# A transformer sandwich on eight cores: the outputs of two attentions turned together by a 128x36 picking matrix

## The chip, the cores and the metric

The kernel runs on the eight NeuronCores of one Trainium2 chip. All cores run one program; each has its own batch row of 512 tokens by 128 features, and no core waits for another. The time is the device time, in microseconds, of the slowest core. Below, PE is the tensor engine (PEld its weight loads), DVE the vector engine, ACT the scalar engine, POOL the GpSimd engine, SP the engine that issues most DMAs.

## What is computed

Four blocks follow each other, each of the form x + layernorm(block(layernorm(x))). The change lies in the third, an attention with 16 heads of width 8 and two sets of keys:

```python
scores   = einsum('bhqd,bhkd->bhqk', q, k)  / SCALE
out_std  = einsum('bhqk,bhkd->bhqd', softmax(scores), v)
scores_p = einsum('bhqd,bhkd->bhqk', q, kp) / SCALE
out_p    = einsum('bhqk,bhkd->bhqd', softmax(scores_p), v)
out      = alpha * out_std + (1.0 - alpha) * out_p
return out.transpose(0, 2, 1, 3).reshape(B, T, C) @ W_O.T
```

The blocks around it are a linear attention with batch statistics (first), a mixture of 16 experts (second), and two layers of local attention with a feed-forward part (fourth).

## The kernel before, in words

The blocks run one after the other on each core, since each needs the rows that the one before leaves. Every engine has its own instruction list, in the order of the code; semaphores tie the lists together.

The 16-head attention works in groups of four heads (G = 4 groups), and for each group first the standard, then the primed attention. That makes 8 steps s, with g = s // 2 the group and a = s % 2 the attention. A step is spread over 8 bodies k of one loop that PE, ACT and DVE each run (s = k // 8 - 1, r = k % 8). In a body PE makes two tiles of scores for the row maxima (L1338), two tiles of scores for the exponentials of an earlier step (L1364), and weighs values with exponentials (`weigh`, L1376). DVE takes a maximum over each maxima tile (`maxima`, L977), ACT the exponentials (L638). At r = 0 PE turns the maxima into the next scores (`turn_maxima`, L1345 and L1348, after two filler matmuls, `stir`, L1202); at some bodies it projects the next heads (L1326) and DVE finishes the projection (`parts`, L966).

`weigh` collects a step in PSUM bank 6: partition 32j + c holds, for head j of the group, value column c (c < 8) and in c = 8 the sum of the exponentials; 23 of 32 partitions of each head are not used. At r = 4 ACT copies the bank into oT (L659), one buffer of 128x512. At r = 7 PE turns oT into bank 7 with four transposes of 128x128 (`turn_output`, L1385), which gives 16 blocks of 32 columns (token tile t, head j). DVE then makes the reciprocal of the 16 sums (L985), multiplies the 16x8 values by it and by alpha or 1 - alpha (L987), and after the second attention of a group adds the two (L993) into att, which lies in o_rows. Bank 7 is shared: `turn_maxima`, `project_heads` and `turn_output` each wait first for the reader of the one before (the variable `free` in PE's loop; after a turned output it is s_onrm, which DVE raises behind L987).

The last step ends the loop: weigh, copy, turn, DVE's output, then eight fillers on PE while DVE finishes, and PE turns the rows of att (L1195) for the output projection (L1427).

POOL builds constants far ahead: among others alpha and 1 - alpha in alpha_sb (L481), after which it raises c_heads, on which PE's and DVE's attention parts wait. `small`, a table of 128x81 floats, comes by the first DMA of ACT's queue.

Of the kernel before, what the change touches and what calls it, by code (L numbers as in the profile page):

```python
# [20 lines left out]
ALU = mybir.AluOpType  # L21
# [8 lines left out]
P = 128  # L30
B, N, D = 8, 512, 128
T = N // P
# [10 lines left out]

HEADS, HD = 16, 8
G = HEADS // 4

LAYERS, LH, LD = 2, 8, 64
INNER = LH * LD
PAIRS = LH // 2
# [6 lines left out]
def build(nc, x, wl0, gb, bp, gate, ew_a, ew_u, ew_d, wl1, alpha, wqkv, qks, wo, lngb, fw1, fb1, fw2, fb2,  # L56
          c_mat, c_sel, c_band, c_small, c_rot, out):
    ctx = ExitStack()
    with ctx:
        def sb(name, shape, dt=F32):  # L60
            return ctx.enter_context(nc.sbuf_tensor(name, shape, dt))
# [5 lines left out]
        ps = ctx.enter_context(nc.psum_tensor("ps", [P, 8, 512], F32))  # L67
# [26 lines left out]
        alpha_sb = sb("alpha_sb", [P, 2])  # L94
# [9 lines left out]
        ident, shift, carry, blocks = (mats[:, i, :] for i in range(4))  # L104
# [2 lines left out]
        sel = sb("sel", [3 * EXPERTS, 8, P], BF16)  # L107
        band_f = part(3 * 4 * N, 2, BACK + P)
        band = sb("band", [P, 2, BACK + P], BF16)
        small = sb("small", [P, 81])  # L110
        half_neg = small[:, 0:16]
        ident_r = sb("ident_r", [P, P], F32R)
        calm = sb("calm", [P, N], BF16)
        iota = small[:, 16:32]
        one_at_hd, zero = small[:, 48:80], small[:, 80:81]
        one = small[:, 17:18]
        q_low, k_low, kp_low, k_one, kp_one = (small[:, 32 + i:33 + i] for i in range(5))
        rot_in = part(3 * 4 * N + 384, 4, T, LD)
        rot = sb("rot", [P, LAYERS, 4, T, LD])
# [57 lines left out]
        v_aug = sb("v_aug", [P, T, HEADS, 32])  # L177
        mx = sb("mx", [P, 2, T, P], F32R)
        prob = part(0, 3, 4, N)
        oT = sb("oT", [P, N])  # L180
        rec = sb("rec", [P, T * 4])
        o_nrm = sb("o_nrm", [P, 2, T * 4, HD])
        att = o_rows

# [19 lines left out]
        l_rec = sb("l_rec", [P, LH])  # L204
        l_p = sb("l_p", [P, LH, 2 * P])
        l_pT = part(7168, 2, 2, 2, P)
        l_oT = oT[:, :].rearrange("p (a n) -> p a n", a=PAIRS)

        s_small = signal("s_small")

# [67 lines left out]
        s_oT = signal("s_oT")  # L278
        s_ops = signal("s_ops")
        s_onrm = signal("s_onrm")  # L280
# [157 lines left out]
        def _(pool):  # L438
# [7 lines left out]
            for c in range(CHUNKS):  # L446
                r = slice(c * CHUNK, (c + 1) * CHUNK)
# [29 lines left out]
            for i in range(3):  # L477
                for r in range(3):
                    pool.tensor_copy(waug[:, i, :, :, r, :],
                                     w1_in[:, i, :].rearrange("p (g j d) -> p g j d", g=G, d=HD))  # L480
            pool.tensor_scalar(alpha_sb[:, 1:2], alpha_sb[:, 0:1], -1.0, 1.0, ALU.mult, ALU.add)  # L481
            pool.drain().then_inc(c_heads, 1)

            def rstd(k, m=T):
# [56 lines left out]
            for l, n in timetable():  # L541
                if 0 <= n - 1 < ALL_PAIRS:
                    norm_probs(l, n - 1)
                t = tile_in(n, PROJECT + 2)
# [15 lines left out]
        def _(act):  # L560
# [86 lines left out]
            for k in range(BODIES):  # L647
                e, s, r = k - EXP_AFTER, k // STEP - 1, k % STEP
                if 0 <= e < EXPS:
                    exps(e)  # L650
                if r == 0 and 0 <= s < STEPS:
                    shifts(s)
                if k in PROJECT_IN:
                    rounded(PROJECT_IN[k])
                if r == 4 and s >= 1:
                    act.wait_ge(s_pv, 8 * s)
                    if s >= 2:
                        act.wait_ge(s_ops, s - 1)
                    act.copy(oT[:, :], ps[:, 6, :]).then_inc(s_oT, 1)  # L659
            columns(2, xT[:, :])  # L660


# [127 lines left out]
        def _(dve):  # L790
# [186 lines left out]
                dve.tensor_reduce(mx[:, s % 2, qt, c:c + 1], ps[:, 3 + n % 3, :], AX.X, ALU.max,  # L977
                                  negate=True).then_inc(s_amax, 1)

            def output(s):  # L980

                g, a = divmod(s, 2)
                dve.wait_ge(s_ops, s + 1)
                o = ps[:, 7, :].rearrange("p (u c) -> p u c", c=32)
                dve.reciprocal(rec[:, :], o[:, :, HD])  # L985
                dve.drain()
                dve.scalar_tensor_tensor(o_nrm[:, a, :, :], o[:, :, 0:HD], alpha_sb[:, a:a + 1],  # L987
                                         rec[:, :].unsqueeze(2).to_broadcast([P, T * 4, HD]), ALU.mult, ALU.mult)\
                    .then_inc(s_onrm, 1)
                dve.drain()  # L990
                if a == 1:
                    first, second = (o_nrm[:, i, :, :].rearrange("p (t j) d -> p t (j d)", t=T) for i in range(2))
                    dve.tensor_tensor(att[:, :, 32 * g:32 * g + 32], first, second, ALU.add)  # L993

            dve.wait_ge(c_heads, 1)
            for i in range(2):
# [1 line left out]
            for k in range(BODIES):  # L998
                s, r = k // STEP - 1, k % STEP
                if k < EXPS:  # L1000
                    maxima(2 * k)
                    maxima(2 * k + 1)
                if k - 1 in PROJECT_IN:
                    parts(PROJECT_IN[k - 1])
                if r == 7 and s >= 1:
                    output(s - 1)
            rows_ready(T)
            dve.wait_ge(s_lout, 1)
            residual_norm(3, ps[:, 1, :].rearrange("p (t d) -> p t d", t=T), xb, o_rows, xc, y, s_var, s_rstd, s_rows)
# [179 lines left out]
        def _(pe):  # L1189
# [188 lines left out]
                                     skip_group_check=True)  # L1378
                last.then_inc(s_pv, 1)

            def turn_output(s):

                pe.wait_ge(s_oT, s + 1)
                for t in range(T):
                    last = pe.transpose(ps[:, 7, t * P:(t + 1) * P], oT[:, t * P:(t + 1) * P], ident)  # L1385
                last.then_inc(s_ops, 1)

            for i in range(2):
# [8 lines left out]
            for k in range(BODIES):  # L1397
                e, s, r = k - EXP_AFTER, k // STEP - 1, k % STEP
                for i in range(2):
                    if k < EXPS:  # L1400
                        scores_for_maxima(2 * k + i)
                    if 0 <= e < EXPS:
                        scores_for_exps(2 * e + i)
                if e < 3:
                    stir(6, 3)
                if k > EXPS and e < EXPS:
                    stir(5, 2)
                if 3 <= e < EXPS + 3:
                    weigh((e - 3) // 2, (e - 3) % 2)
                if r == 0 and 0 <= s < STEPS:  # L1410
                    pe.wait_ge(*free)
                    turn_maxima(s)
                    free = (s_shift, s + 1)
                if k in PROJECT_IN:
                    pe.wait_ge(*free)
                    project_heads(PROJECT_IN[k])
                    free = (s_part, PROJECT_IN[k] + 1)
                if r == 7 and s >= 1:
                    pe.wait_ge(*free)
                    turn_output(s - 1)  # L1420
                    free = (s_onrm, s)
            stir(2, 8)
            turn_rows(2, att)
            stir(2, 2)
# [218 lines left out]
def constants():  # L1643

    mats = np.zeros((P, 4, P), np.float32)
    mats[:, 0] = np.eye(P)
    mats[:, 1] = np.eye(P, k=1)
    mats[P - 1, 2, 0] = 1.0
    mats[:, 3] = np.kron(np.eye(HEADS), np.ones((HD, HD))) * HD ** -0.5
    sel = np.zeros((3 * EXPERTS, 8, P), np.float32)  # L1650
    for e in range(EXPERTS):
        sel[e::EXPERTS, e // 2, HID_E * (e % 2):HID_E * (e % 2) + HID_E] = 1.0
    q, c = np.arange(P)[:, None], np.arange(BACK + P)[None, :]
    band = np.repeat(np.where((q <= c) & (c <= q + BACK), 0.0, NEG)[:, None, :], 2, axis=1)
    small = np.zeros((P, 81), np.float32)
    small[:, 48 + HD] = 1.0
    small[:, 0:16] = -0.5
    small[:, 16:32] = np.arange(16)
    r = np.arange(P) % 32

    small[:, 32] = np.where((r >= 16) & (r < 24), -1.0, 0.0)
    for i in range(2):
        small[:, 33 + i] = np.where((r >= 8) & (r < 16), -1.0, 0.0) + (r == 24 + i)
        small[:, 35 + i] = r == 24 + i
    return [mats, sel, band.astype(np.float32), small, rotary_tables()]
# [56 lines left out]
```

## Time and profile before

| what | value |
|---|---|
| runs shown, us | 390.37, 388.47, 372.6 (median 388.47) |
| profiled execution, us | 372.97 |
| its span on the slowest core (core 7), us | 371.2 |
| spans of all cores, us | 368.0 to 371.2 |
| PE busy, share of the span | 88% |
| DVE, ACT, POOL busy | 65%, 55%, 28% |

The profile is one execution. The span is the time from the first to the last instruction of the slowest core; the 1.8 us between it and 372.97 lie around the program. A busy share is a mean over blocks of different nature, so what a change is worth has to be read in the stage where it lies.

### The profile page before, as it was taken

To read this page: it belongs to the slowest core of one execution; us is meant where nothing else is said; L and a number is where in the kernel's file an instruction comes from. 1 tells how busy PE (TensorE), PEld (TensorE's weight loads), DVE (VectorE), ACT (ScalarE), POOL (GpSimd) and SP (SyncE) were. 2 spreads that over 40 slices of the span, in tenths; PEclk is the share of its full clock that TensorE was granted. 3 is DMA by queue.
4 is the path that set the end of the run, shared out by engine and by line. 5 is a ranking of instruction groups with operands and counts; after the bars stand their busy time and mean duration, and the time that the engine had idled before them with its cause. 6 is when DMAs were issued, how large, how long until landed. Compare 5 with 4: busy or idle time off the path is not lost.

```text
span 371.2 us, 6025 instructions; the slowest of 8 cores (368.0 to 371.2 us)
## 1 busy us (share of the span) xinstructions
PE 326.7 (88%) x2136; PEld 183.5 (49%) x2136; DVE 239.7 (65%) x668; ACT 204.4 (55%) x451; POOL 103.1 (28%) x120
## 2 busy tenths in 40 slices
PE   0698889989999999999999988989988878999883
PEld 0484445534334434434433343657776545777642
DVE  3832753386887887887890067988552889757334
ACT  1443042102177787787787503788883468977511
POOL 1622249081000000000000022766440266654110
PEclk9999999998999999999999999999999999999988
DMA  6994000000000000000000000000000000000000
GB/s 149 339 309 163 0 1 3 1 0 2 0 0 2 1 2 2 0 3 0 2 2 0 2 1 0 2 1 3 0 2 0 2 2 0 2 0 2 2 16 14
DMA packets 4526, 9.54 MB, mean 26 GB/s; under 512 B 1248, under 2 KB 2656, under 8 KB 4368
## 3 DMA queue, kind: packets, MB, share of 16 engines
q1 hardware_dynamic: 4064, 8.58, 7.5%
q10 hardware_dynamic: 432, 0.57, 0.6%
q8 instruction: 17, 0.28, 0.3%
q14 instruction: 13, 0.11, 0.1%
HBM read 8.89 MB, written 0.26 MB: 25 GB/s over the span
## 4 chain that ended last, share of the span: by engine, by line
PE 60%; DVE 15%; issue 9%; DVEq 4%; ACT 4%; POOL 4%; POOLq 2%; DMA 1%; ACTq 0%
PE ps L1376 9%; PE ps L1338 7%; PE ps L1202 5%; PE ps L1364 4%; PE ps L1326 4%; PE ps L1501 3%; PE ps L1514 3%; PE ps L1480 3%; PE ps L1286 3%; PE ps L1451 3%; PE ps L1554 2%; PE ps L1299 2%; PE ps L1528 2%; POOLq L450 2%; DVEq L1065 1%
## 5 line engine op out<-in xcount | busy, mean ns | idle before, releaser
L977 DVE TENSOR_REDUCE mx<-ps 128x1 fp32r<-128x512 f32 x128 | 81.1, 685 | 15.5 <-PE ps L1338 15.3
L638 ACT ACTIVATE arena<-ps 128x512 f32<-128x512 f32 x128 | 69.7, 597 | 17.1 <-PE ps L1364 15.3
L1202 PE MATMUL ps<-calm 128*128 128x512 bf16 x210 | 56.1, 388 | 0.7 <-DVE ln_ve L801 0.7
L488 POOL TENSOR_TENSOR ln_rs<-ln_ve,small 128x2 f32<-128x2 f32 (+1 forms) x10 | 8.3, 826 | 172.5 <-DVE ln_ve L801 143.6
L1376 PE MATMUL ps<-arena,v_aug 128*32 128x256 f32 x512 | 40.3, 390 | 2.9 <-ACT oT L659 2.9
L1338 PE MATMUL ps<-kk,q_max 32*128 32x512 f32 x128 | 34.6, 494 | 0.2 <-DVE mx L977 0.2
L739 ACT ACTIVATE l_p<-ps,l_nb,l_sc 128x192 f32<-128x192 f32 (+1 forms) x64 | 31.8, 508 | 5.4 <-DVE l_nb L1111 5.3
L536 POOL TENSOR_TENSOR l_p<-l_p,l_rec 128x384 f32<-128x384 f32 (+1 forms) x32 | 25.1, 785 | 33.3 <-DVE l_rec L1117 33.2
L1202 PEld LDWEIGHTS ps<-calm 128*128 128x128 bf16 x210 | 18.5, 101 | 28.1 <-issue 12.0
L519 POOL TENSOR_TENSOR rn<-ssq,small 128x8 f32<-128x8 f32 x16 | 26.1, 1639 | 20.9 <-DVE ssq L1067 20.9
L1451 PE MATMUL ps<-wqkv_sb,hT 128*128 128x512 f32 x48 | 25.0, 605 | 4.8 <-DVE wa_sb L1082 2.4
L1364 PE MATMUL ps<-q_exp,kk 32*128 32x512 f32 x128 | 28.0, 407 | 0.0
L1338 PEld LDWEIGHTS ps<-kk,q_max 32*128 32x128 f32 x128 | 13.6, 181 | 27.3 <-DVE mx L977 21.8
L725 ACT COPY arena<-ps 128x512 f32<-128x512 f32 x32 | 18.9, 590 | 14.2 <-PE ps L1501 13.9
L1480 PE MATMUL ps<-arena 128*128 128x192 f32 (+1 forms) x128 | 25.1, 319 | 0.0
L1480 PEld LDWEIGHTS ps<-arena 128*128 128x128 f32 x128 | 20.2, 190 | 6.2 <-issue 5.5
L1514 PE MATMUL ps<-arena 128*64 128x128 f32 x224 | 19.5, 287 | 4.1 <-ACT arena L725 3.1
L1376 PEld LDWEIGHTS ps<-arena,v_aug 128*32 128x32 f32 x512 | 10.5, 108 | 25.0 <-issue 13.2
L1109 DVE TENSOR_REDUCE l_mx<-ps 128x2 f32<-128x384 f32 (+1 forms) x32 | 16.7, 521 | 9.2 <-PE ps L1484 9.1
L1501 PE MATMUL ps<-mats,l_p 128*128 128x128 f32 x112 | 18.9, 286 | 2.8 <-POOL l_p L536 2.3
L1514 PEld LDWEIGHTS ps<-arena 128*64 128x64 f32 x224 | 11.8, 136 | 12.4 <-issue 6.4
L1501 PEld LDWEIGHTS ps<-mats,l_p 128*128 128x128 f32 x112 | 11.8, 140 | 9.0 <-POOL l_p L536 5.7
(234 smaller groups left out, 551.8 us busy)
## 6 DMA issues: line engine op xcount, KB each, us to landing
arena<-x SPq DMA_DIRECT2D x4, 448.0 KB, 10.8
wqkv_sb<-wqkv SPq DMA_DIRECT2D x1, 1536.0 KB, 13.6
fw_sb<-fw SPq DMA_DIRECT2D x1, 682.0 KB, 14.0
wa_sb<-ew_a SPq DMA_DIRECT2D x1, 640.0 KB, 8.7
wd_sb<-ew_d SPq DMA_DIRECT2D x1, 640.0 KB, 10.7
arena<-c_rot SPq DMA_DIRECT2D x1, 512.0 KB, 10.1
wo_sb<-wo SPq DMA_DIRECT2D x1, 512.0 KB, 14.6
fw_sb<-fw SPq DMA_DIRECT2D x1, 384.0 KB, 14.6
```

The costliest lines, as they stand in the source:

```text
L519: pool.tensor_tensor(rn[:, t, c, :], ssq[:, c, :], half_neg[:, 0:LH], ALU.pow)\
L638: act.activation(prob[:, w % 3, 2 * jp + i, :], ps[:, exp_bank(m), :], ACT.Exp, scale=HD ** -0.5).then_inc(s_exp, 1)
L739: last = act.activation(l_p[:, h, lo:2 * P], ps[:, 3 + a % 2, o + lo - BACK:o + BACK + P], ACT.Exp, bias=l_nb[:, h:h + 1], scale=l_sc[:, t ...
L977: dve.tensor_reduce(mx[:, s % 2, qt, c:c + 1], ps[:, 3 + n % 3, :], AX.X, ALU.max, negate=True).then_inc(s_amax, 1)
L1202: pe.matmul(ps[:, bank, :], calm[:, 0:P], calm[:, :], start=True, stop=True)
L1338: pe.matmul(ps[:, 3 + n % 3, :], q_max[r, g % 2, qt * P:(qt + 1) * P], kk[r, g % 2, a, :], start=True, stop=True).then_inc(s_aps, 1)
L1364: pe.matmul(ps[:, exp_bank(m), :], kk[r, g % 2, a, kt * P:(kt + 1) * P], q_exp[r, a, :], start=True, stop=True).then_inc(s_sps, 1)
L1376: last = pe.matmul(ps[32 * j:32 * j + 32, 6, half], v_aug[:, kt, 4 * (s // 2) + j, :], prob[:, w % 3, j, half], start=(kt == 0 and h == 0) ...
L1451: pe.matmul(ps[:, c, :], hT[:, t * P:(t + 1) * P], wqkv_sb[:, l, c, :], start=True, stop=True).then_inc(l_qkv, 1)
L1480: pe.matmul(ps[:, bank, o + lo:o + BACK + P], q_bd[:, 2 * a + e, t * P:(t + 1) * P], kT[:, a, t * P - BACK + lo:(t + 1) * P], start=(e == ...
L1501: last = pe.transpose(ps[:, 5 + a % 2, o:o + P], l_p[:, 2 * a + e, k * P:(k + 1) * P], ident)
L1514: last = pe.matmul(ps[64 * e:64 * e + 64, 7, a * P:(a + 1) * P], v_loc[:, t - 1 + k, h * LD:(h + 1) * LD], l_pT[:, a % 2, e, k, :], start= ...
```

## The change

The change turns the outputs of both attentions of a group together, and no longer with plain transposes. oT gets two buffers, one per attention. `turn_output(g)` runs once per group, at r = 7 of the even steps s = 2, 4, 6, 8: for a = 0, 1 and each of the four token tiles it makes a matmul whose stationary operand is the 128x128 tile of oT and whose moving operand is to_out[:, a, :], a 128x36 matrix. Its columns pick, for each of the four heads, the eight value rows times alpha (or 1 - alpha) and the sum row times one. Bank 7 then holds 8 x 36 columns. DVE makes one reciprocal of 32 sums, one product of 128x256, and the addition as before. POOL builds to_out from two patterns in `small`, which grows from 81 to 153 columns.

```diff
+OUT = 4 * (HD + 1)
...
-        small = sb("small", [P, 81])
+        small = sb("small", [P, 81 + 2 * OUT])
...
+        to_value, to_sum = small[:, 81:81 + OUT], small[:, 81 + OUT:81 + 2 * OUT]
+        to_out = sb("to_out", [P, 2, OUT])
...
-        oT = sb("oT", [P, N])
-        rec = sb("rec", [P, T * 4])
+        oT = sb("oT", [P, 2, N])
+        rec = sb("rec", [P, 2 * T * 4])
...
             pool.tensor_scalar(alpha_sb[:, 1:2], alpha_sb[:, 0:1], -1.0, 1.0, ALU.mult, ALU.add)
+            pool.drain()
+            for a in range(2):
+                pool.tensor_scalar(to_out[:, a, :], to_value, alpha_sb[:, a:a + 1], None, ALU.mult)
+            pool.drain()
+            pool.tensor_tensor(to_out[:, :, :], to_out[:, :, :], to_sum.unsqueeze(1).to_broadcast([P, 2, OUT]), ALU.add)
             pool.drain().then_inc(c_heads, 1)
...
                     act.wait_ge(s_pv, 8 * s)
-                    if s >= 2:
-                        act.wait_ge(s_ops, s - 1)
-                    act.copy(oT[:, :], ps[:, 6, :]).then_inc(s_oT, 1)
+                    if s >= 3:
+                        act.wait_ge(s_ops, (s - 1) // 2)
+                    act.copy(oT[:, (s - 1) % 2, :], ps[:, 6, :]).then_inc(s_oT, 1)
...
-            def output(s):
-
-                g, a = divmod(s, 2)
-                dve.wait_ge(s_ops, s + 1)
-                o = ps[:, 7, :].rearrange("p (u c) -> p u c", c=32)
+            def output(g):
+
+                dve.wait_ge(s_ops, g + 1)
+                o = ps[:, 7, 0:2 * T * OUT].rearrange("p (u c) -> p u c", c=HD + 1)
                 dve.reciprocal(rec[:, :], o[:, :, HD])
                 dve.drain()
-                dve.scalar_tensor_tensor(o_nrm[:, a, :, :], o[:, :, 0:HD], alpha_sb[:, a:a + 1],
-                                         rec[:, :].unsqueeze(2).to_broadcast([P, T * 4, HD]), ALU.mult, ALU.mult)\
+                dve.tensor_tensor(o_nrm[:, :, :, :].rearrange("p a u d -> p (a u) d"), o[:, :, 0:HD],
+                                  rec[:, :].unsqueeze(2).to_broadcast([P, 2 * T * 4, HD]), ALU.mult)\
                     .then_inc(s_onrm, 1)
                 dve.drain()
-                if a == 1:
-                    first, second = (o_nrm[:, i, :, :].rearrange("p (t j) d -> p t (j d)", t=T) for i in range(2))
-                    dve.tensor_tensor(att[:, :, 32 * g:32 * g + 32], first, second, ALU.add)
+                first, second = (o_nrm[:, i, :, :].rearrange("p (t j) d -> p t (j d)", t=T) for i in range(2))
+                dve.tensor_tensor(att[:, :, 32 * g:32 * g + 32], first, second, ALU.add)
...
-                if r == 7 and s >= 1:
-                    output(s - 1)
+                if r == 7 and s >= 2 and s % 2 == 0:
+                    output(s // 2 - 1)
...
-            def turn_output(s):
-
-                pe.wait_ge(s_oT, s + 1)
-                for t in range(T):
-                    last = pe.transpose(ps[:, 7, t * P:(t + 1) * P], oT[:, t * P:(t + 1) * P], ident)
+            def turn_output(g):
+
+                pe.wait_ge(s_oT, 2 * g + 2)
+                for a in range(2):
+                    for t in range(T):
+                        o = (T * a + t) * OUT
+                        last = pe.matmul(ps[:, 7, o:o + OUT], oT[:, a, t * P:(t + 1) * P], to_out[:, a, :],
+                                         start=True, stop=True)
                 last.then_inc(s_ops, 1)
...
-                if r == 7 and s >= 1:
+                if r == 7 and s >= 2 and s % 2 == 0:
                     pe.wait_ge(*free)
-                    turn_output(s - 1)
-                    free = (s_onrm, s)
+                    turn_output(s // 2 - 1)
+                    free = (s_onrm, s // 2)
```

## Rows read from the trace of the kernel before

**Rows 1.** Busy time by engine, the profile page (share of span, instructions).

```profile
span 371.2 us, 6025 instructions; the slowest of 8 cores (368.0 to 371.2 us)
PE 326.7 (88%) x2136; PEld 183.5 (49%) x2136; DVE 239.7 (65%) x668; ACT 204.4 (55%) x451; POOL 103.1 (28%) x120
```

**Rows 2.** Busy time by stretch, core 7: the attention's steady part, with PEclk.

```profile
112.00:213.00 101.00, 97.26 (x814) 41.43 (x815) 70.55 (x121) 75.42 (x140) 0.00 (x0) 1.00 0.01 1
```

**Rows 3.** Chain that ended last, 96 to 245 us: start, us, what.

```profile
206.65 0.59 PE ps L1385 x4
...
212.40 0.63 PE ps L1385 x4
213.03 1.73 PE ps L1202 x8
```

**Rows 4.** Timeline around the first turn: start, us, engine, line, [idle before <-releaser].

```profile
124.03 2.52 DVE L977 TENSOR_REDUCE mx<-ps 128x1 fp32r<-128x512 f32 x4
...
126.00 0.66 PE L1385 MATMUL ps<-mats,oT 128*128 128x128 f32 x4
126.59 0.51 PE L1338 MATMUL ps<-kk,q_max 32*128 32x512 f32 x2
126.70 0.26 DVE L985 RECIPROCAL rec<-ps 128x16 f32<-128x16 f32 x1
127.03 0.35 DVE L987 SCALAR_TENSOR_TENSOR o_nrm<-ps,alpha_sb,rec 128x128 f32<-128x128 f32 x1
127.82 0.11 PEld L1202 LDWEIGHTS ps<-calm 128*128 128x128 bf16 x2 [0.41 <-DVE o_nrm L987]
```

**Rows 5.** Timelines of float32 matmuls with 128x128 weights: 1, 16, 128, 512 moving columns.

```profile
27.75 0.74 PEld L1236 LDWEIGHTS ps<-small,arena 128*128 128x128 f32 x6 [0.71 <-DVE arena L876]
...
45.80 1.06 PE L1277 MATMUL ps<-gate_sb,xT 128*128 128x16 f32 x8 [0.24 <-ACT xT L597]
46.72 1.10 PE L1299 MATMUL ps<-xT,wa_sb 128*128 128x512 f32 x2
...
45.80 0.97 PEld L1277 LDWEIGHTS ps<-gate_sb,xT 128*128 128x128 f32 x8 [0.74 <-ACT xT L597]
...
66.05 1.16 PE L1286 MATMUL ps<-wd_sb,hid 128*128 128x128 f32 x8
67.05 1.02 PE L1299 MATMUL ps<-xT,wa_sb 128*128 128x512 f32 x2
68.01 0.39 PE L1305 MATMUL ps<-disp_T,sel 48*128 48x512 bf16 x1
```

**Rows 6.** DVE's groups by line and shape: busy us, mean ns, idle before.

```profile
L985 DVE RECIPROCAL rec<-ps 128x16 f32<-128x16 f32 x8 | 2.1, 258 | 18.4 <-PE ps L1385 17.7
L1051 DVE TENSOR_TENSOR o_rows<-o_rows,ps 128x256 f32<-128x256 f32 x2 | 0.8, 421 | 1.5 <-PE ps L1563 1.5
```

**Rows 7.** Timeline at the end of the attention: the rows are turned.

```profile
214.56 0.42 PEld L1195 LDWEIGHTS ps<-mats,o_rows 128*128 128x128 f32 x4 [0.31 <-DVEq L906]
```

**Rows 8.** POOL's timeline where the constants are made, then its next wait.

```profile
58.17 0.19 POOL L481 TENSOR_SCALAR alpha_sb<-alpha_sb 128x1 f32<-128x1 f32 x1
...
74.94 1.03 POOL L488 TENSOR_TENSOR ln_rs<-ln_ve,small 128x4 f32<-128x4 f32 x1 [9.34 <-DVE ln_ve L801]
```

**Rows 9.** Start: timeline's first wait on x, GB/s in 40 slices (page), the load of small.

```profile
9.76 1.45 DVE L854 BATCH_NORM_STATS2 r_st<-arena 128x6 f32<-128x128 f32 x7 [0.93 <-DMA arena<-x]
...
GB/s 149 339 309 163 0 1 3 1 0 2 0 0 2 1 2 2 0 3 0 2 2 0 2 1 0 2 1 3 0 2 0 2 2 0 2 0 2 2 16 14
...
small<-c_small ACTq DMA_DIRECT2D x1, 40.5 KB, 4.4
```

**Rows 10.** Spans and granted clock of the dies; stretches of core 7 (columns as rows 2).

```profile
die 0 (median of its cores): 368.7 us, clock 0.995
die 1 (median of its cores): 370.9 us, clock 0.988
...
82.00:84.00 2.00, 2.00 (x3) 0.76 (x3) 1.00 (x3) 0.57 (x1) 2.00 (x5) 0.57 0.00 0
```

More of the change, by code:

```diff
@@ L206, in build @@
         l_pT = part(7168, 2, 2, 2, P)
-        l_oT = oT[:, :].rearrange("p (a n) -> p a n", a=PAIRS)
+        l_oT = oT[:, 0, :].rearrange("p (a n) -> p a n", a=PAIRS)
         s_small = signal("s_small")
@@ L1654, in constants @@
     band = np.repeat(np.where((q <= c) & (c <= q + BACK), 0.0, NEG)[:, None, :], 2, axis=1)
-    small = np.zeros((P, 81), np.float32)
+    small = np.zeros((P, 81 + 2 * OUT), np.float32)
     small[:, 48 + HD] = 1.0
+    for j in range(4):
+        for c in range(HD):
+            small[32 * j + c, 81 + (HD + 1) * j + c] = 1.0
+        small[32 * j + HD, 81 + OUT + (HD + 1) * j + HD] = 1.0
     small[:, 0:16] = -0.5
```

## Prediction

> **What bounds the kernel now.** I read the page first, then the busy time by stretch, then the chain that ended last, then the timeline around one turned output. The page says that PE is the busiest engine by far [rows 1], but that is a mean over four blocks. In the stretch where the change lies, 112 to 213 us, PE is busy for 97.26 of 101.00 us, DVE for 70.55, ACT for 75.42, with PE's clock granted in full [rows 2]. The chain through this stretch is PE work with the turns in it: eight turns of four transposes, of which two stand in the rows, each a link of about 0.6 us [rows 3]. So a microsecond added to PE's list here is a microsecond added to the end, and one saved on DVE or ACT is worth nothing until it releases PE sooner. That is the question for every edit: what does it do to PE's list, and does PE wait longer or less for anything?
>
> **PE's turns, in the loop.** Removed are eight turns. From the start of one to the start of the next matmul is 126.59 - 126.00 = 0.59 us [rows 4], so a group loses 2 x 0.59 = 1.18 us. Added is one turn per group of eight float32 matmuls with 128x128 weights and 36 moving columns. Two things count against it. A transpose here is one instruction (x4 for four token tiles [rows 4]), but an ordinary float32 matmul is two: the four matmuls of the expert gate (L1277, second block), written in the same form (a 128x128 tile of float32 held, a narrow matrix moving), show as x8 [rows 5]. So the new turn is 16 instructions where the old pair of turns was 8. And each has to load 128 columns of weights, however few columns move. The gate's eight instructions with 16 moving columns take 46.72 - 45.80 = 0.92 us from their start to the next line's, 0.115 us each; eight with 128 moving columns take 67.05 - 66.05 = 1.00 us; the six loads with one moving column take 0.74 us and the eight with 16 columns 0.97 us, again 0.115 us per further one [rows 5]. Eight times as many columns cost 0.08 us in eight, so up to 128 columns the load paces the pair. 36 columns lie between 16 and 128 and much nearer to 16: I take 2 x 0.92 = 1.84 us for a turn, with 2 x 1.00 = 2.00 us as the upper bound. That is 1.84 - 1.18 = +0.66 us per group, at most +0.82 us. Three groups lie in the loop: 3 x 0.66 = +1.98 us.
>
> The rows decide here between two statements of one page. The Trainium skill, TensorE: Matmul & The Clock Gate, section Back-to-back issue gap, puts an isolated matmul of up to 64 columns at a floor of about 25 ns from start to start; by that a turn would be 16 x 25 = 400 ns and the four groups would save 4 x (1.18 - 0.40) = 3.1 us. The same page, section LDWEIGHTS, says that a load lasts as long as its stationary operand has columns, over 1.2: for 128 columns 107 ns, so 1.71 us a turn and 4 x 0.53 = 2.1 us lost. The row of the gate, at 115 ns each, sides with the second.
>
> **The last turn and the tail.** The fourth group is turned when nothing else is left, so latency counts. What goes is the turn at 206.65, where PE is filled with fillers and matmuls and the chain is PE: -0.59 us [rows 3]. What grows is the turn at 212.40. Now its result is there 0.63 us after its start; the gate's eight instructions run 1.06 us to the end of the last, so 16 run 1.06 + 8 x 0.115 = 1.98 us: +1.35 us. Then DVE: from 213.03 to 214.56, when PE loads the first rows of att, it takes 1.53 us [rows 3, 7]. Its product grows from 128x128, 0.35 us, to 128x256, for which the nearest row is an addition with one operand in PSUM, 0.42 us: +0.07 us [rows 4, 6]. Its reciprocal goes from 16 to 32 elements; the row is 0.258 us for 16 [rows 6], so the growth lies between nothing (if it is all fixed cost) and 0.26 us (if all goes by elements); I take 0.1 us, nearer to nothing, since a product of eight times as many elements takes only 0.35 us [rows 4]. The eight fillers beside it (1.73 us [rows 3]) end 212.40 + 1.84 + 1.73 = 215.97, the DVE chain at 212.40 + 1.98 + 1.53 + 0.17 = 216.08; so DVE is just the later, and the rows of att are turned 216.08 - 214.56 = 1.52 us later than from the old last turn. Net of the 0.59: +0.93 us.
>
> **DVE's output and the wait for bank 7.** Four reciprocals and four products fall away, the others grow as above; DVE loses about 2 us of work that PE does not wait for. The risk is the wait: behind the turn DVE holds at s_ops, and the next step's maxima are queued behind its output. At the first turn DVE is done with the maxima at 124.03 + 2.52 = 126.55 and takes the reciprocal at 126.70 [rows 4]: with a longer turn it idles about 1.2 us, in which no new scores for maxima are made either, since PE is in the turn. Then PE runs one body and wants bank 7 for the fillers at 127.82, 1.23 us after its turn ended at 126.59 [rows 4]. In the changed kernel the result is there 1.98 - 1.84 = 0.14 us behind the turn's end (from the tail above); with 0.04 us to the reciprocal, 0.26 to 0.52 for it, a gap of 0.07 and 0.42 for the product DVE releases the bank after 0.93 to 1.19 us: hidden, with 0.04 to 0.3 us to spare. The maxima behind it are held up no longer than now, since the addition follows in every second step already. Cost: nothing; if the cover were gone, three waits of the excess. The other four such waits disappear, but PE was busy with its earlier matmuls while its next load waited there, so nothing is won.
>
> **ACT.** It still copies bank 6 eight times. With two buffers its wait for a turn is for one that ended at least four bodies before. Nothing.
>
> **POOL.** Two small products, one addition and two more drains come before c_heads. The small product beside them takes 0.19 us; with the drains I estimate 1 to 1.5 us. POOL then has its fills to do and after them stands idle for 9.34 us until 74.94 [rows 8], and the attention's first projection starts only after the row norm for which POOL waits there. Hidden; without that idle time it would be the 1.5 us.
>
> **The load of `small`.** 40.5 KB become 76.5 KB, by the first transfer of ACT's queue; two more loads on that queue stand behind it. The statistics wait for x at 9.76 while the engines move 149 to 339 GB/s [rows 9]: 36 KB are 0.11 to 0.24 us, if they delay x by their full size, nothing if they fit beside it. I take +0.1 us.
>
> **The sum.** +1.98 + 0.93 + 0.1 = +3.0 us on the profiled execution's 372.97: 376.0 us. With the bounds: at least 4 x 0.66 = 2.6 us (tail hidden by the fillers, start free), at most 3 x 0.82 + 0.93 + 0.16 + 0.16 + 0.24 = 3.95 us: 375.6 to 376.9 us is the case's own range. The median of the three runs shown, 388.47, lies 15.5 us over the profiled execution, which agrees with the third of them (372.6); my forecast is for its level, and the same +3.0 us would stand on the other.
>
> **The rivals.** *A, the moving columns set the pace*: the two 512-column instructions take 68.01 - 67.05 = 0.96 us [rows 5], 0.94 ns a column, so 36 columns would be 34 ns and a turn 0.54 us: 4 x (0.54 - 1.18) = -2.6 us, 370.4 us. For it speaks that the change cuts the columns, which is where long matmuls have their time; against it the 16-column row. Chance 0.08. *B, no change*: the extra PE time falls into slack, 373 us. PE has 3.7 us without work in the stretch [rows 2], where it waits for ACT's copy in the fifth body of a step; but the copy waits for exponentials whose scores PE makes after the turn, so it moves along. Chance 0.08. *C, slower by over 2%*: the weight loads do not run ahead of the matmuls, 36-column matmuls being too short to hide them. In place, the turn; the price per instruction would rise to the whole 1.06 - 7 x 0.115 = 0.26 us that one runs from load to result, a turn to 4.1 us, the sum to 4 x 2.9 = +11.7 us, 385 us. It decides from 2% = 7.5 us on, that is at (1.18 + 7.5 / 4) / 16 = 0.19 us each. The gate's rate speaks against it, though there only eight ran in a row. Chance 0.05. *D, one more stretch at half clock*: at 82 to 84 us this core's granted clock is 0.57, thus largely 1.2 in place of 2.4 GHz; the die of this core has the lower mean clock, 0.988 against 0.995, and is 2.2 us longer than the other [rows 10], which I take as the price of one such stretch. A longer tail, with DVE working and PE waiting, could bring one on behind it: 378.2 us. Against it, the fillers stand in the same place. Chance 0.06. The forecast keeps 0.73.
>
> **Range and chances.** 372.5 to 378.5 us takes in the forecast with its bounds, B and D, and leaves out A and C, 0.13. About 2% is what a measurement of this kernel can tell from no change: 365.5 and 380.4 us. Only C passes it, and a miss of the whole sum: faster 0.02, same 0.91, slower 0.07.
>
> **What would show it.** Right: the new turn's line has 16 matmuls and 16 loads, its loads 0.11 to 0.12 us apart, and the next body's first matmul 1.8 to 2.0 us behind its start; between the first turn's body and the end of the last step the attention is 3 us longer; DVE's product comes at about 0.42 us; the fillers of `turn_maxima` start without delay behind one body; POOL's norm at about 75 us is not later. Wrong: loads 0.03 us apart (A), a longer wait of the fillers for o_nrm (DVE as the bound), 0.19 us and more per load (C), or a clock under 1 after 213 us (D).

## The result, and the profile after

The changed kernel is slower, by more than the noise and by less than 2%: 1.0129 times the time of the kernel before, 95% interval 1.0105 to 1.0153, that is +4.8 us on 372.6. Its two runs of this comparison took 377.46 and 377.64 us, the three of the kernel before 372.33 to 372.84. In its other four runs, 399.09 to 422.62 us (the median of all six is 401.36, for the kernel before 380.65), the granted clock of some cores was held below full for a long part, so from here on I compare times of cores whose mean clock was over 0.96 ("free cores").

Two numbers carry the rest. One is the slowest core's span, which is the time. The other is the stretch from the first maximum (DVE) to the first turn of att's rows (PE), which holds the whole change and little else, read on cores whose clock was full in between. Spans and mean clock of the profiled changed kernel, by core:

```profile
core 0: 375.3 us, clock 0.979
core 1: 372.8 us, clock 0.989
core 2: 373.1 us, clock 0.989
core 3: 373.3 us, clock 0.987
core 4: 372.5 us, clock 0.994
core 5: 375.6 us, clock 0.974
```

Cores 6 and 7 (397.3 and 391.2 us, at 0.902 and 0.916) were held: their granted clock is 0.81 or less from about 51 to 209 us. Four cores lie at 372.5 to 373.3 us; cores 0 and 5 are 2 to 3 us longer at a lower clock. Core 4 stands for the four. Its maxima, its last turn and the rows after it, in DVE's line and the timeline:

```profile
L985 DVE TENSOR_REDUCE mx<-ps x128: 680/684/694, 86.4 to 193.0; 128x1 fp32r<-128x512 f32 x128
...
213.20 1.95 PE L1393 MATMUL ps<-to_out,oT 128*128 128x36 f32 x16 [0.80 <-ACT oT L667]
...
215.18 0.36 DVE L992 RECIPROCAL rec<-ps 128x32 f32<-128x32 f32 x1 [18.80 <-PE ps L1393]
...
215.61 0.42 DVE L994 TENSOR_TENSOR o_nrm<-ps,rec 128x256 f32<-128x256 f32 x1
...
216.71 0.60 PE L1201 MATMUL ps<-mats,o_rows 128*128 128x128 f32 x4
```

The same two ends on core 3 of the kernel before, with its last turn and DVE's two instructions behind it:

```profile
L977 DVE TENSOR_REDUCE mx<-ps x128: 677/681/693, 84.4 to 190.1; 128x1 fp32r<-128x512 f32 x128
...
209.59 0.63 PE L1385 MATMUL ps<-mats,oT 128*128 128x128 f32 x4 [0.80 <-ACT oT L659]
...
210.25 0.26 DVE L985 RECIPROCAL rec<-ps 128x16 f32<-128x16 f32 x1 [5.11 <-PE ps L1385]
210.94 0.35 DVE L987 SCALAR_TENSOR_TENSOR o_nrm<-ps,alpha_sb,rec 128x128 f32<-128x128 f32 x1 [0.43 <-issue]
...
211.78 0.64 PE L1195 MATMUL ps<-mats,o_rows 128*128 128x128 f32 x4
```

So 216.71 - 86.4 = 130.3 us against 211.78 - 84.4 = 127.4 us. On all eight cores of before it is 127.3 to 127.4, on cores 1 to 4 of the changed kernel 130.3: **+2.9 us**. Of this, +1.6 us lie before the last turn (213.20 - 86.4 against 209.59 - 84.4) and +1.3 us from there on. That part of the loss is work in PE's list. The turns themselves are links of the chain on core 4, as they were before [rows 3]:

```profile
138.00 1.91 PE ps L1393 x16
166.73 1.91 PE ps L1393 x16
193.20 1.91 PE ps L1393 x16
213.20 1.95 PE ps L1393 x16
```

Eight links of 0.59 us have become four of 1.91 to 1.95. Around the third turn of core 4 (to set beside [rows 4]; this one lies behind the last maxima):

```profile
193.13 1.86 PEld L1393 LDWEIGHTS ps<-to_out,oT 128*128 128x128 f32 x16 [0.41 <-issue]
193.13 1.98 PE L1393 MATMUL ps<-to_out,oT 128*128 128x36 f32 x16
195.03 0.18 PEld L1370 LDWEIGHTS ps<-q_exp,kk 32*128 32x128 f32 x2
...
195.14 0.36 DVE L992 RECIPROCAL rec<-ps 128x32 f32<-128x32 f32 x1 [1.46 <-PE ps L1393]
...
196.05 0.11 PEld L1208 LDWEIGHTS ps<-calm 128*128 128x128 bf16 x2 [0.44 <-DVE o_nrm L994]
```

195.03 - 193.13 = 1.90 us a turn. The fillers that wait for bank 7 start loading 1.02 us behind the turn, after PE's one body; their load waits 0.44 us for DVE, against 0.41 before [rows 4].

The rest of the loss is in the cores that decide the time. The stretches of cores 0 and 4, with PEclk third from the right, first core 0, with two links of its chain (its second turn, and the fillers behind its last):

```profile
166.28 1.91 PE ps L1393 x16
...
216.23 3.31 PE ps L1208 x8
...
164.00:168.00 4.00, 4.00 (x40) 2.54 (x38) 2.78 (x5) 2.17 (x4) 0.00 (x0) 1.00 0.00 0
168.00:172.00 4.00, 4.00 (x21) 2.04 (x20) 2.27 (x5) 1.09 (x2) 0.00 (x0) 0.57 0.00 2
172.00:176.00 4.00, 4.00 (x32) 1.57 (x30) 2.53 (x4) 3.04 (x6) 0.00 (x0) 1.00 0.00 0
...
216.00:220.00 4.00, 4.00 (x16) 1.93 (x16) 1.07 (x3) 0.00 (x0) 0.00 (x0) 0.57 0.00 0
```

and core 4:

```profile
168.00:172.00 4.00, 3.84 (x36) 2.34 (x36) 2.78 (x6) 1.95 (x4) 0.00 (x0) 1.00 0.01 2
...
216.00:220.00 4.00, 3.76 (x24) 2.34 (x22) 1.16 (x6) 0.58 (x1) 0.00 (x0) 1.00 0.00 0
```

Core 0 runs these two stretches mostly at half clock (1.2 of 2.4 GHz), and what stands directly before each is a new turn: its chain has PE's 16 instructions from 166.28 to 168.19, and the last turn from 214.29 to 216.23. Core 5 shows the same two. Their distance from first maximum to turned rows is 133.4 and 133.3 us in place of 130.3, so a stretch costs 3.1 / 2 = 1.6 us. No core of the kernel before has one between its first maximum and its turned rows. Outside this part both kernels have some: cores 5 to 7 of the kernel before run at half clock around 82 and 356 us, its cores 0, 2 and 3 at neither place. Its slowest core was 371.2; in the two runs at 377.46 and 377.64 us the slowest cores were 375.6 and 375.8 us, at mean clocks of 0.974 to 0.984, while the cores at 0.996 and over ended at 371.5 to 371.7, against 368.0 for the one such core of before (0.997). So the loss divides into about 3 us on every core (2.9 by the stage, 3.5 to 3.7 by these few spans), and a further 1.5 to 1.9 us on the core that sets the time. No trace was kept of these two runs; that their share is the clock's rests on the spans and mean clocks, which are those of cores 0 and 5.

### The profile page after: what moved, and what is told of

It is laid out like the page before. It is cut to its first block, busy times and chain, and to the rows that moved or that the text cites. A ratio compares the mean times of both kernels' runs of the same rounds, so it can differ in the third digit from the quotient of the medians.

```text
span 397.3 us, 6073 instructions; the slowest of 8 cores (372.5 to 397.3 us)
## 1 busy us (share of the span) xinstructions
PE 354.9 (89%) x2168; PEld 195.0 (49%) x2168; DVE 239.3 (60%) x660; ACT 204.5 (51%) x451; POOL 104.4 (26%) x123
## 4 chain that ended last, share of the span: by engine, by line
PE 65%; DVE 12%; issue 9%; ACT 4%; DVEq 4%; POOL 3%; POOLq 2%; DMA 1%; ACTq 0%
PE ps L1382 11%; PE ps L1344 8%; PE ps L1208 6%; PE ps L1370 5%; PE ps L1332 4%; PE ps L1510 3%; PE ps L1523 3%; PE ps L1489 3%; PE ps L1292 3%; PE ps L1460 3%; PE ps L1305 2%; PE ps L1563 2%; PE ps L1393 2%; PE ps L1537 2%; POOLq L453 1%
## 5 line engine op out<-in xcount | busy, mean ns | idle before, releaser
L985 DVE TENSOR_REDUCE mx<-ps 128x1 fp32r<-128x512 f32 x128 | 82.0, 686 | 35.3 <-PE ps L1344 33.2
L1208 PE MATMUL ps<-calm 128*128 128x512 bf16 x210 | 59.4, 407 | 0.7 <-DVE ln_ve L809 0.7
L1382 PE MATMUL ps<-arena,v_aug 128*32 128x256 f32 x512 | 47.7, 455 | 2.5 <-ACT oT L667 2.5
L1344 PE MATMUL ps<-kk,q_max 32*128 32x512 f32 x128 | 37.9, 575 | 0.0
L1344 PEld LDWEIGHTS ps<-kk,q_max 32*128 32x128 f32 x128 | 14.4, 212 | 34.9 <-DVE mx L985 27.8
L1370 PE MATMUL ps<-q_exp,kk 32*128 32x512 f32 x128 | 30.1, 460 | 0.0
L958 DVE TENSOR_TENSOR hid<-ps,act_h 128x512 f32<-128x512 f32 x10 | 6.8, 690 | 17.6 <-ACT act_h L618 17.6
```

The costliest lines, as they stand in the source:

```text
L1208: pe.matmul(ps[:, bank, :], calm[:, 0:P], calm[:, :], start=True, stop=True)
L1344: pe.matmul(ps[:, 3 + n % 3, :], q_max[r, g % 2, qt * P:(qt + 1) * P], kk[r, g % 2, a, :], start=True, stop=True).then_inc(s_aps, 1)
L1370: pe.matmul(ps[:, exp_bank(m), :], kk[r, g % 2, a, kt * P:(kt + 1) * P], q_exp[r, a, :], start=True, stop=True).then_inc(s_sps, 1)
L1382: last = pe.matmul(ps[32 * j:32 * j + 32, 6, half], v_aug[:, kt, 4 * (s // 2) + j, :], prob[:, w % 3, j, half], start=(kt == 0 and h == 0) ...
```

## The experiments

Theory 1: the loads of 128 columns, 16 to a turn, set what the turns cost, and nothing that DVE saves counts. Theory 2: the stretches at half clock belong to the 16 short matmuls of a turn. Rivals: the moving columns set the price (A); the pairing does; the tail or the chip makes the stretches. Spans are those of free cores. On the other cores of these profiles ("held cores") the clock is 0.81 or less from about 22 to 180 us. Of the changed kernel's free cores in its six runs, 14 of 38 had 375 us or more (one expectation below says 16, a miscount).

**Sixty-four columns.**

```diff
-OUT = 4 * (HD + 1)
+OUT = 64
...
-                o = ps[:, 7, 0:2 * T * OUT].rearrange("p (u c) -> p u c", c=HD + 1)
+                o = ps[:, 7, 0:2 * T * OUT].rearrange("p (u c) -> p u c", c=OUT // 4)
```

> The changed kernel with 64 moving columns in place of 36 (16 per head, the rest zeros): same 16 loads of 128 columns per turn, nearly twice the columns. If the loads pace the turn (theory 1), a turn stays at 1.90 to 1.95 us from its start to the next matmul (36 columns: 1.90) and first maximum to turned rows stays at 130.3 us on a core without a clock dip (before 127.3, changed 130.3). If the moving columns set it (rival A), a turn grows by 64/36. If the clock dips behind the turns come from how little the array does in them (theory 2), the stretches at half clock behind the turns at 168 to 172 and 216 to 220 us become rarer and the slowest core comes nearer to the cores without them: ratio to before about 1.008 in place of 1.013; if they come by the tail's length alone, they stay.

A turn on a free core:

```profile
192.02 2.00 PE L1393 MATMUL ps<-to_out,oT 128*128 128x64 f32 x16
193.95 0.50 PE L1370 MATMUL ps<-q_exp,kk 32*128 32x512 f32 x2
```

1.93 us against 1.90 with 36 columns: 78% more columns, 2% more time. First maximum to turned rows is 130.4 us on both free cores of the profile. The moving columns do not set the price; rival A falls. On theory 2: 12 free cores, all between 371.0 and 372.8 us, a median of 371.9 against 369.2 before on this chip, none at 375, and no half-clock stretch behind a turn on the two profiled ones. There is no ratio to before for it, so the 1.008 stays untested.

**One instruction per matmul.**

```diff
+        oT_r = sb("oT_r", [P, 2, N], F32R)
+        to_out_r = sb("to_out_r", [P, 2, OUT], F32R)
...
-                    act.copy(oT[:, (s - 1) % 2, :], ps[:, 6, :]).then_inc(s_oT, 1)
+                    act.copy(oT_r[:, (s - 1) % 2, :], ps[:, 6, :]).then_inc(s_oT, 1)
...
-                        last = pe.matmul(ps[:, 7, o:o + OUT], oT[:, a, t * P:(t + 1) * P], to_out[:, a, :],
+                        last = pe.matmul(ps[:, 7, o:o + OUT], oT_r[:, a, t * P:(t + 1) * P], to_out_r[:, a, :],
```

> The changed kernel with oT and to_out as float32r, which rounds both operands of the turn: one instruction per matmul in place of two, thus 8 loads per turn. Theory 1: a turn is 8 x 0.115 = 0.92 to 1.0 us, first maximum to turned rows 130.3 - 4 x 0.93 = 126.6 us (before 127.3), and the time is 0.7 us under before on cores without a dip. If the doubling of instructions is not the price (the weights of 128 columns come at another pace, or DVE's output has become the bound), it stays above 129.

```profile
190.32 1.07 PE L1397 MATMUL ps<-to_out_r,oT_r 128*128 128x36 f32 x8
191.32 0.50 PE L1374 MATMUL ps<-q_exp,kk 32*128 32x512 f32 x2
```

Half the instructions, 1.00 us in place of 1.90, same columns, same DVE work. First maximum to turned rows is 126.7 and 126.8 us on the two free cores of the profile, as theory 1 had it (126.6). Free cores: median 368.5 us of 12, the kernel before 369.2 of 22 on this chip; none at 375. The ratio of 1.0008 (0.9979 to 1.0038) says no measurable difference from before.

**The first half of a turn does not wait for the second copy.**

```diff
-                pe.wait_ge(s_oT, 2 * g + 2)
                 for a in range(2):
+                    pe.wait_ge(s_oT, 2 * g + 1 + a)
```

> The changed kernel with one wait moved: the turn of the first attention's four tiles waits for its own copy only, the second four for the second copy. In the loop nothing changes (both copies are three bodies old). At the end PE stands idle for 0.8 us before the last turn, waiting for ACT's copy; the first eight instructions (0.92 us) now fit there. Expected: the last turn ends 0.8 us earlier, first maximum to turned rows 129.5 us on a core without a dip. If the tail is set by DVE or the fillers instead, less than 0.3 us.

All cores of the profiled execution were held at 0.81 for a part of the attention, so the 129.5 us could not be read. The end of the attention, where core 5 ran at full clock, shows the wait gone:

```profile
225.20 1.93 PE L1382 MATMUL ps<-arena,v_aug 128*32 128x256 f32 x32
227.06 1.98 PE L1393 MATMUL ps<-to_out,oT 128*128 128x36 f32 x16
228.87 1.89 PE L1208 MATMUL ps<-calm 128*128 128x512 bf16 x8
```

The turn starts as weighing ends, with no 0.80 us of waiting in its row. The 8 free cores have a median of 371.4 us, their shortest 369.6 against 370.8 for the changed kernel on any chip; none is at 375. The ratio to before is 1.043 (1.0352 to 1.0509). It does not measure the edit: seven of the eight profiled cores ran 3 to 36 us at half clock behind turns, as cores of the changed kernel without the edit do (below). The eighth, core 5, had no such stretch and took 139.3 us from first maximum to turned rows, while held cores of the 64-column kernel on the same chip took 140.5 to 140.8. That points to about 1 us, on one core; the size stays open.

**Picking without pairing.**

```diff
-                pe.wait_ge(s_oT, 2 * g + 2)
-                for a in range(2):
+                pe.wait_ge(s_oT, g + 1)
+                for a in (g % 2,):
...
-                if r == 7 and s >= 2 and s % 2 == 0:
+                if r == 7 and s >= 1:
```

(DVE's output runs per step again, with the product of 128x128, and ACT's copy waits for the turn of two steps before.)

> Picking without pairing: every step has its own turn with four float32 matmuls of 36 columns (8 turns of 8 instructions), DVE's output per step as before the change. Theory 1: the same 64 instructions over the run, 8 x (0.95 - 0.59) = +2.9 us on before, first maximum to turned rows 130.2 us, as with the pairing: the pairing itself is worth nothing, the picking costs all. If pairing was costly or worth something by itself, it differs from 130.3 by more than 0.5. Theory 2: spells of low work on the array are half as long (0.95 us), so fewer or no half-clock stretches behind the turns.

130.8 us on both free cores of the profile, 0.5 over the paired turns; a turn of eight goes from 123.89 to 124.90, 1.01 us, as each turn pays its start: 8 x (1.01 - 0.59) = 3.4 us, and 127.35 + 3.4 = 130.75. So the picking costs it all, and the pairing gives 0.5 us back, which I had put at nothing. Free cores: 8, 371.6 to 373.7 us, none at 375.

**The changed kernel again, and 64 columns again, on one chip.**

> The changed kernel as it is, on the same chip as the three beside it: the control for theory 2. If the extra half-clock stretches behind its turns are its own, some of its otherwise undisturbed cores show them again (so far 16 of 38 such cores had a span of 375 us or more, with stretches at half clock at 168 to 172 and 216 to 220 us, the others 371.1 to 374.3); if they belonged to the first chip, none does and the spans lie at 371 to 373 us.

3 of 14 free cores at 375 us or more (375.3, 375.9, 382.4). Core 5 of the profiled run, mean clock 0.975:

```profile
168.00:172.00 4.00, 4.00 (x22) 2.25 (x23) 2.27 (x5) 1.22 (x3) 0.00 (x0) 0.57 0.01 2
...
216.00:220.00 4.00, 4.00 (x15) 1.98 (x12) 1.07 (x3) 0.10 (x1) 0.00 (x0) 0.57 0.00 0
```

The same two places as on the first chip, and 133.0 us from first maximum to turned rows; core 4, without them, has 130.3. So they belong to the kernel, not to the first chip, and only some cores get them. The three free cores whose traces show them (cores 0 and 5 there, core 5 here) also ran at half clock around 46 us, long before the first turn; the five free cores whose traces show none did not. In kernels without narrow turns a core with the stretch around 46 us has none in the attention (core 4 of the kernel before, core 5 of the transposes written as matmuls).

> 64 moving columns again, beside the control. Theory 2 (the stretches come from how little moves through the array in a turn of 36 columns): undisturbed cores at 371 to 373 us, none at 375 or more, while the control has some. If the first 12 such cores were luck, the share is that of the control.

10 free cores, 370.9 to 374.0 us, none at 375. With both runs together: 36 columns 17 of 52 free cores at 375 or more, 64 columns 0 of 22, and none among 78 of the kernel before on these chips. That supports theory 2, but cores of one run are not independent, and on this one chip it is 3 of 14 against 0 of 10. The third experiment, with the same 36 columns on the chip of the first 64-column run, adds 0 of 8 there.

The traces of the held cores speak more plainly, since they show the stretches themselves and not only spans. Core 1 of the changed kernel and core 1 with 64 columns, both on this chip, each behind its second turn, which starts at 180.9 and at 180.6 us:

```profile
184.00:208.00 24.00, 24.00 (x118) 9.44 (x116) 12.36 (x20) 11.54 (x22) 0.00 (x0) 0.51 0.00 1
...
184.00:208.00 24.00, 23.48 (x205) 10.58 (x202) 20.87 (x34) 19.94 (x37) 0.00 (x0) 1.00 0.01 2
```

Between first maximum and turned rows, 15 of the 16 held cores with 36 columns (the changed kernel's two profiled executions and the third experiment's) have at least one stretch at half clock, each beginning within 2 us of the end of a turn; of the 14 held cores with 64 columns none has one, and they take 140.2 to 140.8 us, against 143.1 to 153.9 for the changed kernel on this chip. Chip by chip it is 7 of 8 against 0 of 6 and 6 of 6 against 0 of 8.

**Both mends together.** The diffs of the second and third experiment in one kernel.

> Both mends together: float32r operands (8 instructions a turn, 0.95 us) and the first four tiles of a turn not waiting for the second copy. From the float32r run alone (first maximum to turned rows 126.7 us) less what the four tiles take at the end (4 x 0.115 = 0.46 us): 126.3 us against 127.3 before; undisturbed cores about 1 us under those of the kernel before. If the tail is bound elsewhere: 126.7.

The end on a free core:

```profile
207.06 0.62 PE L1397 MATMUL ps<-to_out_r,oT_r 128*128 128x36 f32 x4
207.20 0.59 ACT L671 CAST oT_r<-ps 128x512 fp32r<-128x512 f32 x1 [1.35 <-PE ps L1386]
...
207.84 0.62 PE L1397 MATMUL ps<-to_out_r,oT_r 128*128 128x36 f32 x4 [0.15 <-ACT oT_r L671]
...
210.05 0.60 PE L1205 MATMUL ps<-mats,o_rows 128*128 128x128 f32 x4
```

Half of the last turn runs under ACT's copy. First maximum to turned rows is 126.2 us on both free cores of the profile, 1.1 us under before. Free cores: median 368.0 us of 14, before 369.4 of 24.

**Transposes written as matmuls, in the kernel before.**

```diff
-                    last = pe.transpose(ps[:, 7, t * P:(t + 1) * P], oT[:, t * P:(t + 1) * P], ident)
+                    last = pe.matmul(ps[:, 7, t * P:(t + 1) * P], oT[:, t * P:(t + 1) * P], ident, start=True, stop=True)
```

> The kernel before with its 32 transposes written as float32 matmuls against the same 128x128 identity: nothing else changed. Theory 1 (a float32 matmul is two instructions with a load each): a turn goes from 0.59 to 1.00 us, 8 x 0.41 = +3.3 us, first maximum to turned rows 130.6 us; that would be the whole price of the change without its pairing and its narrow matrix. If transposes and matmuls of float32 cost the same, 127.3 us. Theory 2: no more stretches at half clock than before, since 128 columns move.

```profile
123.96 1.16 PE L1385 MATMUL ps<-mats,oT 128*128 128x128 f32 x8
125.05 0.19 PEld L1338 LDWEIGHTS ps<-kk,q_max 32*128 32x128 f32 x2
```

131.3 to 131.4 us on the four free cores of the profile: +4.0, not +3.3, since a turn is 125.05 - 123.96 = 1.09 us and not the 1.00 of the expert block: 8 x (1.09 - 0.59) = 4.0. It is the direct price of giving up the transpose. 16 free cores, 371.6 to 374.6 us; none at 375, and no stretch at half clock in the attention on any of the eight cores, with 128 columns moving.

**More work on DVE, in the kernel before.**

```diff
+                if s + 1 < STEPS:
+                    for i in range(2):
+                        dve.tensor_tensor(o_more[:, i, :, :], o_nrm[:, a, :, :], o_nrm[:, a, :, :], ALU.add)
                 if a == 1:
```

> The kernel before with two more additions of 128x128 on DVE (0.29 us each) behind its release of bank 7, in every step but the last: 7 x 0.58 = 4.1 us more on DVE in the loop. Theory 1 (PE's list sets the loop, the vector work saved by the change is worth nothing): first maximum to turned rows stays at 127.3 us within 0.3, undisturbed cores at 367.5 to 371. If DVE's work counts, up to +4.1 us.

In the lines of a free core the extra work is there, and the two ends of the attention stand as before:

```profile
L994 DVE TENSOR_TENSOR o_more<-o_nrm 128x128 f32<-128x128 f32 x14 | 3.4, 288 | 0.6
...
L978 DVE TENSOR_REDUCE mx<-ps x128: 677/681/693, 85.7 to 191.3; 128x1 fp32r<-128x512 f32 x128
...
212.97 0.60 PE L1199 MATMUL ps<-mats,o_rows 128*128 128x128 f32 x4
```

212.97 - 85.7 = 127.3 us; free cores at a median of 368.7 us, before 369.0 on this chip. The 14 additions (3.4 us of DVE's busy time) cost nothing, so the 2 us that the change takes off DVE could bring nothing.

**Both mends, timed again.**

> The float32r turn with its first half not waiting for the second copy, timed again in more rounds: from the undisturbed cores of the run before (median 368.0 us against 369.4 of the kernel before on that chip) a ratio of 0.996 to before, and first maximum to turned rows at 126.2 us again. If the float32r kernels have their own clock stretches, some undisturbed cores lie above 371.

Ratio to before 0.9983, interval 0.9961 to 1.0006: no measurable difference. Free cores: median 368.1 us of 14, highest 368.7, before 369.0 of 32. By the free cores this version is 0.9 us under before; the ratio agrees in sign but does not show it. The 126.2 us could not be read again, since all eight cores of this profile were held for a part of the attention. The free cores show no clock stretches of its own, but 3 of the 8 held ones do: with eight instructions of 36 columns to a turn, 10 of 20 held cores in the three float32r profiles have one, 3 us long, behind the first turn (without pairing, also eight to a turn, 2 of 6).

## Why the prediction was right and wrong

**PE's turns: right.** A turn was put at 1.84 us from the expert gate's eight; it takes 1.90. The 16 instructions per turn are there, and 64 columns cost what 36 cost. The Trainium skill's two statements on TensorE: Matmul & The Clock Gate part here as the row of the gate had it: 1.90 / 16 = 119 ns each, near the 107 ns of its section LDWEIGHTS and far from the 25 ns that Back-to-back issue gap has for an isolated matmul. That the load of 128 columns sets this pace, and not the count of instructions, is argued and not shown, since no run changed the columns held. For it speak the matmuls of `weigh`, with 32 columns held and 256 moving: 32 of them take (227.06 - 225.20) / 32 = 58 ns each in the rows of the third experiment, and their single loads are shorter (core 4 of the changed kernel; ns, least, median, most):

```profile
L1393 PEld LDWEIGHTS ps<-to_out,oT x64: 186/192/192, 137.9 to 214.8; 128*128 128x128 f32 x64
...
L1382 PEld LDWEIGHTS ps<-arena,v_aug x512: 106/109/110, 107.5 to 211.8; 128*32 128x32 f32 x171
```

**The tail and DVE: right in the sum, with some luck.** I added 0.1 us for the reciprocal of 32: it takes 0.36 us against 0.26 [rows 6]. The product takes 0.42, as put. DVE releases bank 7 about 1 us behind the turn, within the 0.93 to 1.19 us that I had. The sum of loop and tail was 1.98 + 0.93 = 2.91 us; first maximum to turned rows grew by 130.3 - 127.35 = 2.9 us. But two misses of 0.2 us cancel in it. Up to the last turn I had 1.98 - 0.59 = +1.39 us and it is +1.6 (turns of 1.90). From the last turn on I had +1.52 and it is +1.3: the gap of 0.43 us that stood before DVE's product is now 0.07, so DVE is no longer the later of the two, and the loads of att's rows follow the fillers without a wait.

**POOL: hidden, as said.** On core 4 of the changed kernel the next wait is shorter by 1.5 us than before [rows 8], out of 9.34:

```profile
57.60 0.76 POOL L487 TENSOR_SCALAR to_out<-small,alpha_sb 128x36 f32<-128x36 f32 x2 [0.17 <-issue]
58.50 0.31 POOL L489 TENSOR_TENSOR to_out<-to_out,small 128x72 f32<-128x72 f32 x1
...
74.01 1.04 POOL L496 TENSOR_TENSOR ln_rs<-ln_ve,small 128x4 f32<-128x4 f32 x1 [7.84 <-DVE ln_ve L809]
```

**The load of `small`: not to be seen.** It landed in 3.5 us, 4.4 before, and the first statistics that wait for x began at 9.01 us, 9.76 before [rows 9]. The 0.1 us is smaller than what two executions differ by at this place; no run tested it alone.

**The clock: wrong, and this is the step that failed.** The sum took the clock to stay as it was in the profiled execution. It put a further stretch at half clock at nothing (rival D, 0.06), and it said of the higher level, 388.47 us, that "the same +3.0 us would stand on the other". Neither held. At the level of the forecast the sum gave 376.0 us, a ratio of 1.008; measured are 1.0129, and 377.46 and 377.64 us. The missing 1.6 us fits rival D. At the other level 388.47 to 390.37 us became 399.09 to 422.62, not 3.0 us more. The profiled one of these, 399.09 us, shows what the sum left out there: its slowest core, core 6, had the clock at half for 26 us behind its first two turns, and took 151.8 us from first maximum to turned rows, where held cores with 64 columns, on two other chips, took 140.2 to 140.8. How much of the rest lies there, and why cores of either kernel are held at 0.81, no run shows. Two more sentences of that step failed. "A longer tail, with DVE working and PE waiting, could bring one on behind it": there is one behind the last turn, but also one behind a turn in the middle of the loop, with PE's list full, so it is not the tail. "Against it, the fillers stand in the same place": the fillers ran at half clock themselves, 3.31 us in place of 1.73 on core 3. What I missed is that two turns with PE equally busy, of 36 and of 64 columns, can leave the clock different behind them (0.51 against 1.00 in the pair of rows above); I costed the turn in time only. The price of one was put at 2.2 us and measured 1.6; two on one core made 3.1. The 2.2 us was misread: it is the difference of two dies [rows 10], and each core of the longer one has two such stretches outside the attention (cores 5 to 7 around 82 and 356 us), not one. The range of 372.5 to 378.5 us was built for the clock of the profiled execution alone; four of the six runs lie above it.

**The rivals.** A fell (64 columns). B fell: nothing was absorbed. C fell: a turn is 1.90 us, 0.119 us an instruction, and not 3.0 us. A single load is recorded with 0.19 us, but 16 of them take 1.86 us together, so they overlap; the sign "0.19 us and more per load" has to be read on their distance. Faster by over 2% was rightly put at next to nothing.

What stays open: what about 36 columns in place of 64 makes the clock fall; why the stretch around 46 us and those behind the turns come on the same free cores; why on held cores a stretch can last up to 36 us; and whether 64 columns remove them or only make them rare.

## What to carry to other kernels

Count the instructions and the loads that an operation becomes on PE, not its columns: a float32 transpose was one instruction with a load, the float32 matmul that replaced it two with two, and cutting its output from 128 to 36 columns gave almost none of it back. Work taken off an engine that the chain does not go through (here DVE) is worth nothing, and a run with more of it shows that for the price of a few lines. Where matmuls get narrow, look at the granted clock in the stretch behind them on every core, since the slowest core sets the time; here 28 columns of zeros more cost 0.03 us a turn, and no traced core had the stretches with them.

## What had not been expected of the hardware

PE was busy without a break in the loop, and yet its granted clock fell to half for most of 4 us behind a 1.9 us turn of 16 instructions with 36 moving columns, at the same two places on two chips, on 17 of 52 free cores by their spans; with 64 columns, at nearly the same 1.93 us, on none of 22. On cores held at 0.81 it was 15 of 16 by their traces, against none of 14, and there single stretches lasted up to 36 us. A float32 matmul with 128 moving columns took 1.09 us for eight instructions in the attention and 1.00 us in the expert block [rows 5].
